# Attention inside a four-part kernel: scores and turned probabilities share four PSUM banks, and a pair's maxima and Exps are written side by side

## The chip, the core and the metric

The program runs on one NeuronCore of a Trainium2 chip. Its engines work through separate queues, each in its own written order, and meet only in semaphores: TensorE (PE, matmuls and transposes), VectorE (DVE), ScalarE (ACT), GpSimd (POOL) and SyncE (SP, which issues transfers). The metric is the device time of one execution in microseconds (us); lower is better.

## The reference, cut to what matters

Eight sequences of 512 tokens with 256 features pass a layer of attention gated by a mixture of 64 experts, and then a layer of a selective state-space model (SSM) gated by a forest of eight binary trees.

```
x = X                                            # 8 x 512 x 256
xn = layernorm(x)
s = attention(xn)          # 16 heads of 64, 4 key/value groups, softmax over 512 keys, Wpost, plus xn
g = silu(experts(xn))      # top 8 of 64 experts
x = x + s * g
xn = layernorm(x)
s = selective_ssm(xn)      # 512 channels x 16 states, scan over 512 tokens
g = silu(trees(xn))
x = x + s * g
```

The change is in `attention`: for each head `raw = Q K^T`, `attn = softmax(raw)`, `A = attn V`.

## The kernel before, in words

**One order for all engines.** The function `in_order` walks through the whole program once for each engine and calls the same steps in the same order; each engine's class writes only its own part of a step, with its waits. So a step is a row in five queues, and an engine may run ahead of the others until a semaphore holds it. The attention and the trees are a "filler": their steps are dealt out between the steps of the leading work (routing, table of slots, experts, then the SSM). In the SSM stage one SSM step (`ssm_step` and `ssm_mid`; one of 16 states of one of four blocks of 128 channels) gets about two attention steps. An SSM step is: POOL makes the input product (L1661), ACT the decay as an Exp (L1160), DVE the scan (L1536), then DVE (L1541) or POOL (L1667) multiplies by C, and POOL adds pairs to the sum by a transfer (L1677). POOL also gathers the experts' rows of the next sequence (L1639).

**One attention step.** A sequence takes 64 steps n, one for each of 16 heads times 4 tiles of 128 queries; step m = n is head j = m % 2 of a pair of heads, so steps n and n + 1 (n even) are one "pair": the same queries for two heads. For one m the work is, in order: scores on PE (one 128x512 matmul into a bank of PSUM, L1779), the row maximum on DVE (L1252), the Exp with a row sum on ACT into SBUF (`Pr`, L1043), four transposes on PE back into a bank of PSUM (`turn_p`, L1786), a copy on ACT into SBUF (`PT`, L1025), and, for both heads of a pair at once, the product with V on PE (`values`, L1798). The same steps hold, now and then, the next pair's Q product and the next group's K product (L1739, copied by ACT at L1011 and L1006) and the spread of the row sums' inverses (L1806, copied at L1032). These three borrow the "spare" score bank. DVE then scales (L1265), and after the last pair `att_post` multiplies by Wpost.

**What sets the order.** Before, scores use a ring of three banks (0 to 2) and every turned tile uses bank 3. At step n PE writes first `turn_p(n - 3)`, then, for n even, both scores of the pair n, n + 1; for n odd the products or the spread, and `values(n - 5)`. DVE writes the maximum of n - 1. ACT writes the copy of n - 3 and the Exp of n - 1. The waits: `turn_p` waits for the copy of the tile before it (`att_pt`), since both use bank 3; the scores of a pair wait for the Exp of n - 2 (`att_exp`), which frees the bank of n + 1; products and spread wait for an Exp too.

## Time and profile before

| | |
|---|---|
| three runs | 2688.45 us median (2687.07 to 2696.65) |
| the profiled execution | 2689.84 us, its span from first to last instruction 2687.7 us |
| mean granted clock of TensorE | 0.945 of full speed |
| attention of sequence 0 | about 48 to 266 us, beside routing and the table of slots |
| attention of sequence 1 | about 300 to 672 us, beside the table's end, the experts and the first gathers |
| attention of sequences 2 to 7 | 818-990, 1097-1266, 1374-1542, 1642-1809, 1914-2093 and 2198-2378 us, beside the SSM |
| between them and at the end | trees, the Wpost product, and 310 us of SSM without attention |

Times in the views are us from the span's start. "Busy" of an engine leaves out waiting; a wait is put down to the instruction that ended it.

### The profile page before, as it was taken

What the parts mean: (1) busy time and instruction counts of PE and PEld (TensorE: products, weight loads), DVE (VectorE), ACT (ScalarE), POOL (GpSimd) and SP (SyncE); (2) the same over time, 40 slices, a digit from 0 to 9 for tenths busy, and PEclk for the clock granted to TensorE, in tenths of its full rate; (3) what the DMA queues carried; (4) which work ended last, traced back from release to release, by engine and by line L of the source; (5) the groups of instructions that cost most, each with busy time, mean ns of one, the idle gap of its engine ahead of it and who ended that gap; (6) DMA issues with size and microseconds to landing.
All of it is one profiled execution on the core that took longest, in us unless ns stands there. A gap on an engine that the chain in (4) does not pass through costs nothing.

```text
span 2687.7 us, 38166 instructions
## 1 busy us (share of the span) xinstructions
PE 2259.2 (84%) x13155; PEld 1413.0 (53%) x13192; DVE 1847.3 (69%) x2832; ACT 1772.0 (66%) x3282; POOL 1737.7 (65%) x1416
## 2 busy tenths in 40 slices
PE   5777989999688989888989898989889979988761
PEld 4444567775454556445655465456445645554441
DVE  5778555543347876786667767776677666879888
ACT  3556633446278777878677867786778668756862
POOL 1000255416768898878798789887977797656566
PEclk9888989999899999999999999999999989999895
DMA  4000278874566667655764485447534854477776
GB/s 160 24 20 5 89 192 235 233 207 82 92 133 124 119 148 167 121 106 111 173 121 98 102 187 114 96 108 178 113 80 88 189 111 90 87 163 165 177 168 152
DMA packets 282033, 344.50 MB, mean 128 GB/s; under 512 B 66160, under 2 KB 211505, under 8 KB 281841
## 3 DMA queue, kind: packets, MB, share of 16 engines
q0 software_dynamic: 84080, 175.67, 35.0%
q1 hardware_dynamic: 175248, 144.83, 18.7%
q10 hardware_dynamic: 22512, 21.57, 2.4%
q8 instruction: 105, 1.72, 0.3%
q14 instruction: 88, 0.71, 0.1%
HBM read 198.26 MB, written 26.80 MB: 84 GB/s over the span
## 4 chain that ended last, share of the span: by engine, by line
POOL 27%; issue 15%; PE 15%; ACT 8%; DVE 7%; DMA 1%; POOLq 0%; another core or an unknown queue 0%; DVEq 0%; ACTq 0%
POOL arena L1661 11%; POOL acc_sb L1639 8%; POOL arena L1667 4%; POOL arena L1677 4%; DVE bank L1536 3%; PE bank L1944 2%; PE bank L1913 2%; PE bank L1786 2%; PE bank L1739 2%; PE bank L1779 2%; DMA x<-in_X 1%; PE bank L1798 1%; ACT bank L1160 1%; PE bank L1836 1%; ACT Pr L1043 1%
## 5 line engine op out<-in xcount | busy, mean ns | idle before, releaser
L1661 POOL TENSOR_TENSOR arena<-arena 128x512 f32<-128x512 f32 x512 | 872.6, 1781 | 17.1 <-DVE arena L1527 17.1
L1252 DVE TENSOR_REDUCE negmax<-bank 128x1 f32<-128x512 f32 x512 | 341.0, 681 | 260.7 <-PE bank L1779 260.2
L1639 POOL DMA_INDIRECT acc_sb<-ybuf,slot_idx x256 | 421.0, 1645 | 126.1 <-DMA ybuf<-arena 61.4
L1160 ACT ACTIVATE bank<-arena,A_sb 128x512 f32<-128x512 f32 x512 | 353.1, 694 | 160.4 <-DVE arena L1541 134.3
L1667 POOL TENSOR_TENSOR arena<-arena 128x512 f32<-128x512 f32 x192 | 295.6, 1540 | 230.9 <-DVE arena L1536 230.4
L1536 DVE TENSOR_TENSOR_SCAN bank<-bank,arena 128x512 f32<-128x512 f32 x320 | 390.4, 1220 | 73.9 <-ACT bank L1160 39.3
L1043 ACT ACTIVATE Pr<-bank,negmax 128x512 f32<-128x512 f32 x512 | 359.5, 702 | 115.6 <-DVE negmax L1252 115.4
L1786 PE MATMUL bank<-ident,Pr 128*128 128x128 f32 x2048 | 341.0, 291 | 70.5 <-ACT PT L1025 70.0
L1025 ACT COPY PT<-bank 128x512 f32<-128x512 f32 x512 | 304.1, 594 | 142.2 <-PE bank L1786 127.4
L1786 PEld LDWEIGHTS bank<-ident,Pr 128*128 128x128 f32 x2048 | 229.3, 145 | 309.3 <-ACT PT L1025 179.5
L1677 POOL DMA_DIRECT2D arena<-arena x255 | 279.7, 1097 | 121.5 <-DVE arena L1541 121.2
L1779 PE MATMUL bank<-Kp,Qp 64*128 64x512 f32 x1024 | 302.7, 669 | 60.6 <-ACT Pr L1043 54.7
L1798 PE MATMUL bank<-PT,V_sb 128*64 128x128 f32 x4096 | 285.9, 283 | 4.4 <-ACT PT L1025 2.4
L1798 PEld LDWEIGHTS bank<-PT,V_sb 128*64 128x64 f32 x4096 | 223.2, 139 | 98.8 <-issue 92.8
L1536 DVE TENSOR_TENSOR_SCAN arena<-bank,arena 128x512 f32<-128x512 f32 x192 | 232.8, 1212 | 37.7 <-ACT bank L1160 26.2
L1541 DVE TENSOR_TENSOR arena<-bank,arena 128x512 f32<-128x512 f32 x320 | 221.3, 691 | 11.0
L1630 POOL DMA_INDIRECT arena<-rows,arena x128 | 128.9, 1007 | 113.5 <-DVE arena L1444 57.3
L1779 PEld LDWEIGHTS bank<-Kp,Qp 64*128 64x128 f32 x1024 | 80.1, 191 | 115.6 <-ACT Pr L1043 81.8
L1889 PE MATMUL bank<-arena 128*128 128x256 f32 x512 | 126.4, 390 | 12.4 <-DVE arena L1466 12.4
L1836 PE MATMUL bank<-Wpost_sb,AT 128*128 128x256 f32 x512 | 118.8, 392 | 18.9 <-DVE AT L1265 18.2
L1739 PE MATMUL bank<-xaT,Wq_sb 128*128 128x512 f32 x256 | 126.8, 619 | 7.6 <-ACT Pr L1043 7.2
L1836 PEld LDWEIGHTS bank<-Wpost_sb,AT 128*128 128x128 f32 x512 | 99.7, 197 | 36.5 <-DVE AT L1265 19.7
(215 smaller groups left out, 3710.9 us busy)
## 6 DMA issues: line engine op xcount, KB each, us to landing
arena<-arena POOLq DMA_DIRECT2D x255, 512.0 KB, 5.3
arena<-bc_dram SPq DMA_DIRECT2D x256, 256.0 KB, 3.8
ybuf<-arena ACTq DMA_DIRECT2D x64, 256.0 KB, 4.6
arena<-in_w_gate SPq DMA_DIRECT2D x64, 128.0 KB, 3.0
arena<-in_w_up SPq DMA_DIRECT2D x64, 128.0 KB, 4.2
arena<-in_w_down SPq DMA_DIRECT2D x64, 128.0 KB, 4.9
arena<-in_X SPq DMA_DIRECT2D x8, 512.0 KB, 8.4
s_sb<-in_X SPq DMA_DIRECT2D x8, 512.0 KB, 6.4
```

Of the source, the lines that this page charges most:

```text
L1025: act.copy(PT[:, m % RING_P, :, :].rearrange("p a b -> p (a b)"), bank[PROBT][:, :]).then_inc(att_pt, 1)
L1043: act.activation(Pr[:, m % RING_P, :], bank[m % RING_S_ATT][:, :], ACT.Exp, bias=negmax[:, m % RING_STAT:m % RING_STAT + 1], accum_out=row ...
L1160: act.activation(bank[DECAY[g % 2]][:, :], dt_sb[:, size_slot(b, cb), :], ACT.Exp, scale=A_sb[:, cb, n:n + 1]).then_inc(ssm_decay, 1)
L1252: dve.tensor_reduce(negmax[:, m % RING_STAT:m % RING_STAT + 1], bank[m % RING_S_ATT][:, :], AX.X, ALU.max, negate=True).then_inc(att_max, 1)
L1536: dve.tensor_tensor_scan(v if c_by_pool(m) else decay, decay, v, 0.0, ALU.mult, ALU.add).then_inc(ssm_scan, 1)
L1639: pool.indirect_dma_start(acc_sb[:, i, :], None, ybuf, bass.IndirectOffsetOnAxis(ap=slot_idx[:, b * TILES + i, k:k + 1], axis=0), bounds_c ...
L1661: pool.tensor_tensor(st_sb[:, g % RING_S, :], u_sb[:, size_slot(b, cb), :], B_sb[:, load % RING_BC, :], ALU.mult).then_inc(ssm_input, 1)
L1667: pool.tensor_tensor(v, v, C_sb[:, load % RING_BC, :], ALU.mult).then_inc(ssm_c_pool, 1)
L1677: pool.dma_start(whole(xy[:, b % 2, cb - PAIR_CB + 1:cb + 1, :]), whole(st_sb[:, first:first + PAIR_CB, :]), accum_op=ALU.add).then_inc(ss ...
L1779: pe.matmul(bank[m % RING_S_ATT][:, :], Qp[own, p % 2, i * P:(i + 1) * P], Kp[own, p // 2 % 2, :], start=True, stop=True).then_inc(att_sco ...
L1786: ins = pe.transpose(bank[PROBT][:, c * P:(c + 1) * P], Pr[:, m % RING_P, c * P:(c + 1) * P], ident[:, :])
L1798: ins = pe.matmul(bank[AV][j * HD:(j + 1) * HD, i * P:(i + 1) * P], V_sb[:, c, g * HD:(g + 1) * HD], PT[:, (m + j) % RING_P, c, :], start= ...
```

## The change

It has three parts. The ring of score banks grows from three to four, and `turn_p(m)` transposes the tile's probabilities back into the bank that held its scores, so bank 3 is no longer a bank for turned tiles alone. `LAG_T` goes from 3 to 2, and at an even step PE writes the scores of the pair ahead of `turn_p`. DVE writes the maxima of n - 1 and n together at odd n, and ACT both Exps, with the copies of products, spread and inverses around them. A bank is now free for new scores when its turned tile has been copied (`att_pt`), not when its Exp is done (`att_exp`); products and spread wait for `att_pt` likewise. What each instruction computes stays the same.

```diff
-RING_S_ATT, RING_P, RING_STAT = 3, 4, 4
+RING_S_ATT, RING_P, RING_STAT = 4, 4, 4
-LAG_EXP, LAG_T, LAG_AV, LAG_RAN = 1, 3, 4, 5
+LAG_T, LAG_AV, LAG_RAN = 2, 4, 5
...
 ACT
+            def copy_turned(self, b, m):
...
-                    act.copy(PT[:, m % RING_P, :, :].rearrange("p a b -> p (a b)"), bank[PROBT][:, :]).then_inc(att_pt, 1)
+                    act.copy(PT[:, m % RING_P, :, :].rearrange("p a b -> p (a b)"), bank[m % RING_S_ATT][:, :]).then_inc(att_pt, 1)
+            def att_step(self, b, n):
+                self.copy_turned(b, n - LAG_T)
+                if n % 2 == 0:
+                    return
                 p, at = n // PAIR_STEPS, n % PAIR_STEPS
...
+                self.exponent(b, n - 1)
+                if at == K_AT and p + 1 < PAIRS and p % 2:
+                    self.copy_k(b, (p + 1) // 2, spare(n))
                 if at == Q_AT and p + 1 < PAIRS:
                     self.copy_q(b, p + 1, spare(n))
-                m = n - LAG_EXP
+                self.exponent(b, n)
...
 DVE
             def att_step(self, b, n):
-                m = n - LAG_EXP
-                if 0 <= m < ATT_STEPS:
+                for m in (n - 1, n) if n % 2 and n < ATT_STEPS else ():
                     w.wait_ge(att_scored, b * ATT_STEPS + m + 1)
...
 PE
+            def spare_free(self, b, n):
+                w.wait_ge(att_pt, b * ATT_STEPS + min(n - RING_S_ATT + 2, ATT_STEPS))
             def product_q(self, b, p, n):
-                w.wait_ge(att_exp, b * ATT_STEPS + n - 1)
+                self.spare_free(b, n)
...
             def score(self, b, n):
-                if n + 1 >= RING_S_ATT:
-                    w.wait_ge(att_exp, b * ATT_STEPS + n + 1 - RING_S_ATT + 1)
+                if n >= RING_S_ATT:
+                    w.wait_ge(att_pt, b * ATT_STEPS + n + 1 - RING_S_ATT + 1)
...
             def turn_p(self, b, m):
                 w.wait_ge(att_exp, b * ATT_STEPS + m + 1)
-                w.wait_ge(att_pt, b * ATT_STEPS + m)
-                w.wait_ge(att_v, 2 * (b + 1))
                 for c in range(TILES):
-                    ins = pe.transpose(bank[PROBT][:, c * P:(c + 1) * P], Pr[:, m % RING_P, c * P:(c + 1) * P], ident[:, :])
+                    ins = pe.transpose(bank[m % RING_S_ATT][:, c * P:(c + 1) * P], Pr[:, m % RING_P, c * P:(c + 1) * P], ident[:, :])
...
             def att_step(self, b, n):
+                if n % 2 == 0 and n < ATT_STEPS:
+                    self.score(b, n)
                 if 0 <= n - LAG_T < ATT_STEPS:
                     self.turn_p(b, n - LAG_T)
                 if n % 2 == 0:
-                    if n < ATT_STEPS:
-                        self.score(b, n)
                     return
```

On TensorE, this is the stretch of sequence 3 from just behind a Q product to the next K product, before (bank3 takes turned tiles, bank0 to bank2 scores, bank4 the products with V; L1779 scores, L1786 turned tiles):

```order
L1786 MATMUL bank3<-ident,Pr 128x128 [waits att_pt]
L1786 MATMUL bank3<-ident,Pr 128x128 x3
L1779 MATMUL bank1<-Kp,Qp 128x512 [waits att_q,att_exp]
L1779 MATMUL bank2<-Kp,Qp 128x512
L1786 MATMUL bank3<-ident,Pr 128x128 [waits att_pt]
L1786 MATMUL bank3<-ident,Pr 128x128 x3
L1798 MATMUL bank4<-PT,V_sb 64x128 x8
L1786 MATMUL bank3<-ident,Pr 128x128 [waits att_pt,att_exp]
L1786 MATMUL bank3<-ident,Pr 128x128 x3
L1779 MATMUL bank0<-Kp,Qp 128x512 [waits att_exp]
L1779 MATMUL bank1<-Kp,Qp 128x512
```

The same place on TensorE in the changed kernel (L1784 scores, L1789 turned tiles, L1801 products with V):

```order
L1784 MATMUL bank2<-Kp,Qp 128x512 [waits att_q,att_pt]
L1784 MATMUL bank3<-Kp,Qp 128x512
L1789 MATMUL bank0<-ident,Pr 128x128 [waits att_exp]
L1789 MATMUL bank0<-ident,Pr 128x128 x3
L1789 MATMUL bank1<-ident,Pr 128x128 [waits att_exp]
L1789 MATMUL bank1<-ident,Pr 128x128 x3
L1801 MATMUL bank4<-PT,V_sb 64x128 x8
L1784 MATMUL bank0<-Kp,Qp 128x512 [waits att_pt]
L1784 MATMUL bank1<-Kp,Qp 128x512
```

The scores have moved ahead of both turned tiles and wait for a copy, where they waited for an Exp; the turned tiles wait for their Exp, where they waited for a copy.

On ScalarE, this is the same place, from the copy of Q to the copy of K, before (bank6 and bank7 hold the SSM's decays, bank5 its other products):

```order
L1011 COPY Qp<-bank1 128x512 [waits att_scored,att_qmm]
L1043 ACTIVATE Pr,rowsum<-bank2,negmax 128x512 [waits att_max]
L1160 ACTIVATE bank7<-arena,A_sb 128x512 [waits ssm_c_dve]
L1106 ACTIVATE arena<-bank5,chan_sb 128x512 [waits ssm_in]
L1025 COPY PT<-bank3 128x512 [waits att_turned]
L1043 ACTIVATE Pr,rowsum<-bank0,negmax 128x512 [waits att_max]
L1160 ACTIVATE bank6<-arena,A_sb 128x512 [waits ssm_scan]
L1025 COPY PT<-bank3 128x512 [waits att_av,att_turned]
L1043 ACTIVATE Pr,rowsum<-bank1,negmax 128x512 [waits att_max]
L1025 COPY PT<-bank3 128x512 [waits att_turned]
L1043 ACTIVATE Pr,rowsum<-bank2,negmax 128x512 [waits att_max]
```

And in the changed kernel (L1055 Exps, L1024 copies of turned tiles, L1167 decays):

```order
L1055 ACTIVATE Pr,rowsum<-bank0,negmax 128x512 [waits att_max]
L1011 COPY Qp<-bank2 128x512 [waits att_scored,att_qmm]
L1055 ACTIVATE Pr,rowsum<-bank1,negmax 128x512 [waits att_max]
L1167 ACTIVATE bank7<-arena,A_sb 128x512 [waits ssm_c_dve]
L1113 ACTIVATE arena<-bank5,chan_sb 128x512 [waits ssm_in]
L1024 COPY PT<-bank0 128x512 [waits att_av,att_turned]
L1167 ACTIVATE bank6<-arena,A_sb 128x512 [waits ssm_scan]
L1024 COPY PT<-bank1 128x512 [waits att_turned]
L1055 ACTIVATE Pr,rowsum<-bank2,negmax 128x512 [waits att_max]
L1055 ACTIVATE Pr,rowsum<-bank3,negmax 128x512 [waits att_max]
```

Copies and Exps stood in turn; now both copies come first and both Exps behind them, the copy of Q stands between the Exps, and a decay of the SSM can stand between the two copies.

## Rows read from the trace of the kernel before

**Rows 1.** Windows view, engines' busy time in four stretches.
```profile
core 0: us, PE busy (x) PEld busy (x) DVE busy (x) ACT busy (x) POOL busy (x), PEclk, DMA share, GB/s
85.00:241.00 156.00, 114.39 (x784) 69.59 (x787) 123.36 (x318) 82.97 (x174) 2.41 (x4) 0.87 0.05 16
615.00:672.00 57.00, 56.00 (x452) 33.87 (x452) 20.09 (x35) 42.98 (x99) 44.37 (x29) 1.00 0.54 87
...
1642.00:1809.00 167.00, 151.93 (x1014) 84.03 (x1016) 131.38 (x165) 136.91 (x291) 139.64 (x107) 0.98 0.47 100
...
2198.00:2378.00 180.00, 159.94 (x1036) 90.44 (x1036) 138.81 (x184) 136.67 (x290) 121.93 (x95) 0.95 0.44 98
```

**Rows 2.** Chain that ended last, 1642 to 1809 us, shares by line.
```profile
by line: issue 30.6%; POOL arena L1661 26.0%; POOL acc_sb L1639 22.3%; POOL arena L1667 12.1%; POOL arena L1677 9.2%; POOLq L71 0.3%; POOLq L1639 0.2%
```

**Rows 3.** Waits of PE, 818 to 2378 us: total us, times, longest.
```profile
PE bank L1786 <- ACT PT L1025: 65.9, 103, 2.6
PE bank L1779 <- ACT Pr L1043: 30.5, 24, 5.1
PE bank L1806 <- ACT Pr L1043: 12.8, 8, 2.7
...
PE bank L1739 <- ACT Pr L1043: 9.8, 7, 3.0
```

**Rows 4.** Waits of DVE, 818 to 2378 us.
```profile
DVE negmax L1252 <- PE bank L1779: 172.8, 117, 5.2
```

**Rows 5.** Waits of POOL, 818 to 2378 us.
```profile
POOL arena L1667 <- DVE arena L1536: 218.4, 84, 7.3
POOL arena L1677 <- DVE arena L1541: 36.0, 7, 9.0
```

**Rows 6.** Waits of ACT, 818 to 2378 us.
```profile
ACT Pr L1043 <- DVE negmax L1252: 50.3, 37, 4.9
...
ACT Qp L1011 <- PE bank L1739: 44.6, 43, 2.3
```

**Rows 7.** Waits of DVE, 85 to 241 us (beside routing).
```profile
DVE negmax L1252 <- PE bank L1779: 27.5, 11, 5.9
```

**Rows 8.** Timeline of PE, 1728 to 1731 us: start, us, instructions.
```profile
1727.93 1.13 PE L1779 MATMUL bank<-Kp,Qp 64*128 64x512 f32 x4
1728.99 0.66 PE L1786 MATMUL bank<-ident,Pr 128*128 128x128 f32 x4
1729.48 0.60 PE L1806 MATMUL bank<-ident,rowinv 128*128 128x128 f32 x4
1730.01 1.09 PE L1798 MATMUL bank<-PT,V_sb 128*64 128x128 f32 x16
```

**Rows 9.** Costliest groups of the page: busy us, mean ns, idle before.
```profile
L1160 ACT ACTIVATE bank<-arena,A_sb 128x512 f32<-128x512 f32 x512 | 353.1, 694 | 160.4 <-DVE arena L1541 134.3
...
L1043 ACT ACTIVATE Pr<-bank,negmax 128x512 f32<-128x512 f32 x512 | 359.5, 702 | 115.6 <-DVE negmax L1252 115.4
...
L1025 ACT COPY PT<-bank 128x512 f32<-128x512 f32 x512 | 304.1, 594 | 142.2 <-PE bank L1786 127.4
```

**Rows 10.** Timeline of ACT, 1712 to 1716 us: around a copy of Q.
```profile
1712.77 0.25 ACT L1043 ACTIVATION_READ_ACCUMULATOR Pr<-bank,negmax 128x1 f32 x1
1713.15 0.58 ACT L1025 COPY PT<-bank 128x512 f32<-128x512 f32 x1
1715.09 0.58 ACT L1011 COPY Qp<-bank 128x512 f32<-128x512 f32 x1 [1.35 <-PE bank L1739]
```

**Rows 11.** Timeline of ACT, 104 to 109 us.
```profile
104.76 1.28 ACT L1043 ACT_TABLE_LOAD   x1
106.06 0.69 ACT L1043 ACTIVATE Pr<-bank,negmax 128x512 f32<-128x512 f32 x1
```

**Rows 12.** Timelines of PE and DVE at the same place: scores, then their maximum.
```profile
106.89 1.13 PE L1779 MATMUL bank<-Kp,Qp 64*128 64x512 f32 x4 [1.15 <-ACT Pr L1043]
...
108.05 0.69 DVE L1252 TENSOR_REDUCE negmax<-bank 128x1 f32<-128x512 f32 x1 [2.14 <-PE bank L1779]
```

More of the change, by code:

```diff
@@ L622, in build_program @@
     bank = [ctx.enter_context(nc.psum_tensor(f"bank{i}", [P, SEQ], fp32)) for i in range(8)]
-    PROBT, AV, SIDE = 3, 4, 5
+    AV, SIDE = 4, 5
     K_LEAD, Q_LEAD = 0, 1
@@ L1024, in att_step @@
                     w.wait_ge(att_av, (place - RING_P) // 2 + 1 if m >= RING_P else b * ATT_STEPS // 2)
-                    act.copy(PT[:, m % RING_P, :, :].rearrange("p a b -> p (a b)"), bank[PROBT][:, :]).then_inc(att_pt, 1)
+                    act.copy(PT[:, m % RING_P, :, :].rearrange("p a b -> p (a b)"), bank[m % RING_S_ATT][:, :]).then_inc(att_pt, 1)
[3 more added lines that the diff above has]
+                    return
                 p, at = n // PAIR_STEPS, n % PAIR_STEPS
-                if at == K_AT and p + 1 < PAIRS and p % 2:
-                    self.copy_k(b, (p + 1) // 2, spare(n))
                 if at == SPREAD_AT and p >= 1:
@@ L1032, in att_step, with exponent @@
                     act.copy(inv_bc[:, :], bank[spare(n)][:, :]).then_inc(att_invbc, 1)
+                self.exponent(b, n - 1)
+                if at == K_AT and p + 1 < PAIRS and p % 2:
+                    self.copy_k(b, (p + 1) // 2, spare(n))
                 if at == Q_AT and p + 1 < PAIRS:
                     self.copy_q(b, p + 1, spare(n))
-                m = n - LAG_EXP
+                self.exponent(b, n)
+                if at == 1 and p >= 1:
+                    w.wait_ge(att_rec, PAIRS * b + p)
+                    w.wait_ge(att_invmm, PAIRS * b + p - 1)
+                    act.copy(rowinv[:, :, :], wide(rowrec[:, :], [[1, PAIR_STEPS], [0, HD]])).then_inc(att_inv, 1)
+            def exponent(self, b, m):
                 if 0 <= m < ATT_STEPS:
@@ L1044, in att_step @@
                                    accum_out=rowsum[:, p % 2, 2 * i + j:2 * i + j + 1]).then_inc(att_exp, 1)
-                p, at = n // PAIR_STEPS, n % PAIR_STEPS
-                if at == 1 and p >= 1:
-                    w.wait_ge(att_rec, PAIRS * b + p)
-                    w.wait_ge(att_invmm, PAIRS * b + p - 1)
-                    act.copy(rowinv[:, :, :], wide(rowrec[:, :], [[1, PAIR_STEPS], [0, HD]])).then_inc(att_inv, 1)
             def exp_step(self, n):
@@ L1714, in att_begin @@
                 w.wait_ge(att_norm, 2 * (b + 1))
-                w.wait_ge(att_exp, ATT_STEPS * b)
+                w.wait_ge(att_pt, ATT_STEPS * b)
                 w.wait_ge(pool_const, 2)
@@ L1751, in att_lead @@
                 w.wait_ge(att_xT, 2 * (b + 1))
-                w.wait_ge(att_exp, b * ATT_STEPS)
                 if j == 0:
@@ L1770, in score @@
                     p, i, j = att_place(m)
-                    if m >= RING_S_ATT:
-                        w.wait_ge(att_exp, b * ATT_STEPS + m - RING_S_ATT + 1)
-                    else:
-                        w.wait_ge(att_v, 2 * b + 1 if m < 2 else 2 * (b + 1))
-                        w.wait_ge(att_exp, b * ATT_STEPS)
+                    if 2 <= m < RING_S_ATT:
+                        w.wait_ge(att_v, 2 * b + m - 1)
                     w.wait_ge(att_q, PAIRS * b + p + 1)
@@ L1803, in spread @@
                 w.wait_ge(att_inv, PAIRS * b + p + 1)
-                w.wait_ge(att_exp, b * ATT_STEPS + min(n - 1, ATT_STEPS))
+                self.spare_free(b, n)
                 for i in range(TILES):
@@ L1831, in att_post @@
                 w.wait_ge(att_at, HEADS // 2 * (b + 1))
-                w.wait_ge(att_exp, ATT_STEPS * (b + 1))
+                w.wait_ge(att_pt, ATT_STEPS * (b + 1))
                 w.wait_ge(att_invbc, PAIRS * (b + 1))
@@ L1902, in tree_begin @@
                 w.wait_ge(x1_norm, 2 * (b + 1))
-                w.wait_ge(att_exp, ATT_STEPS * attended(b))
+                w.wait_ge(att_pt, ATT_STEPS * attended(b))
                 w.wait_ge(tree_act, 2 * TREES * b)
```

4 lines of the change are left out of this document (1 added, 3 removed).

## The prediction

> **What bounds the kernel now.** I read the windows first, then the chain that ended last, then the waits of each engine, and last the timelines.
>
> The windows show no single full engine where attention runs beside the SSM. From 1642 to 1809 us TensorE is busy 151.9 of 167 us, GpSimd 139.6, ScalarE 136.9 and VectorE 131.4; from 2198 to 2378 us TensorE 159.9 of 180 [rows 1]. So TensorE comes nearest to full, at about 90%, and what is left is waiting. That TensorE can do better shows from 615 to 672 us, where it is busy 56.0 of 57 us [rows 1].
>
> The chain from 1642 to 1809 us runs through GpSimd alone, with 30.6% "issue" [rows 2]. I don't take this as GpSimd being full: it waited 218.4 us in 84 waits for VectorE's scan (L1667) and 36.0 us for VectorE's product (L1677) over the six stretches [rows 5], and VectorE waited 172.8 us in 117 waits for scores on TensorE [rows 4]. The queues are in order, so a maximum that waits for scores holds up the scan written behind it, and that holds GpSimd.
>
> TensorE's own waits between 818 and 2378 us that belong to attention are four: turned tiles for the copy out of bank 3, 65.9 us; scores for an Exp, 30.5; the spread, 12.8; the products, 9.8 [rows 3]. Together 119.0 us.
>
> In the first stage, 85 to 241 us, VectorE leads (123.4 of 156 us busy [rows 1]) and waits 27.5 us in 11 waits for scores [rows 7]. One such wait shows the cause: the Exp is preceded by a table load of 1.28 us and takes 0.69; the scores waited 1.15 us for it, and the maximum 2.14 us for the scores [rows 11, 12].
>
> Elsewhere (experts, trees, the last 310 us) the change has no instruction, or TensorE is full already (615 to 672 us); I cost it at nothing there.
>
> **What the change removes.** All four waits of rows 3 lose their cause: consecutive tiles turn into different banks, and scores, products and spread no longer wait for an Exp. In ScalarE's queue the copy that now frees the scores stands ahead of the pair's two Exps, so scores are let go about one Exp and its accumulator read earlier, 0.70 + 0.25 us [rows 9, 10]. No instruction is added or dropped, and no transfer or queue of SyncE or GpSimd is touched.
>
> **What it adds.** The trace of before shows none of the new waits, so I bound each by rows; a pair of steps occurs 32 times in a sequence, 192 times in the six.
> - *Products and spread for a copy.* At step n they wait for the copy of tile n - 3. That copy (0.59 us, rows 9) runs beside the turning of tile n - 2 (0.66, rows 8). Bounds: nothing, and one copy, 0.59. I take 0.15 for the handing over, as the copy and the turning are nearly equal: 17 of them in a sequence (7 Q, 3 K, 7 spreads beside others), 102 in all, 15 us.
> - *Scores for a copy.* From the end of the second turned tile PE has the V product, 1.09 us [rows 8], before the next pair's scores. ScalarE needs one copy, 0.59, and where a decay stands between the two copies, as the order shows, 0.69 more [rows 9]: 1.28 us plus a handing over, so some 0.35 late. Where a product or spread stands in between it is covered. That leaves about 90 pairs; with a decay in between in half of them, 45 x 0.35 = 16 us. Bounds: 0 and 192 x 0.35 = 67.
> - *Turned tiles for their Exp.* PE has both scores (1.13 us) and the first turned tile (0.66) to do [rows 8] while ScalarE does two Exps and one accumulator read, 2 x 0.70 + 0.25 = 1.65 us [rows 9, 10]; so with maxima in time nothing is left over. Exps waited 50.3 us for maxima [rows 6]; half of that reaching PE is 25 us. Bounds: 0 and the whole 50.
> - *The maxima side by side.* Both scores of a pair are one burst on PE, so the second maximum waits for nothing more; a scan behind them stands 0.69 us later at some steps and earlier at others. I cost it at nothing; the cover is that POOL runs steps ahead, and if that is gone it is the third case below.
> - *The copy of Q between the Exps.* It stood ahead of its Exp and waited 44.6 us for products in 43 waits [rows 6], as in the row with 1.35 us [rows 10]; now one Exp fills that time. ScalarE gains, the end does not by itself.
>
> **The sum.** SSM stretches: 119 - (15 + 16 + 25) = 63 us off TensorE. Not all of it can arrive: scans wait for other things too. As 172.8 of the 254.4 us that GpSimd waited for VectorE (218.4 + 36.0) have a counterpart in VectorE waiting for scores [rows 4, 5], I let two thirds pass: 42 us. First stage: half of the 27.5 us [rows 7], since scores then wait for a copy and not for a table load with an Exp: 14 us. Together 56 us off the profiled execution's own 2689.84 us: 2634 us. The median run is 1.4 us below that execution, so 2633 us, 2.1% less. By the bounds of the additions the gain lies between two thirds of 119 - 60 - 67 - 50, that is below zero, and 119 + 27.
>
> **A rule beside it.** Bank 3 as the only bank for turned tiles shows as 65.9 us of waiting [rows 3]. The Trainium skill, Perfetto Trace Analysis, section Matmuls, says that independent groups of matmuls should rotate through different PSUM banks so that the evacuation of one overlaps the next. The trace agrees as to bank 3; taken alone it would give back the 65.9 us and 2624 us. It leaves out that here the rotation is paid for with the scores' own banks, which now stay taken until the copy; hence the second item above.
>
> **Rivals.**
> 1. *More: the waits go and nothing takes their place* (additions near their lower bounds). For it: ScalarE and VectorE are busy under 83% [rows 1]. Then 119 us and most of the 27.5 go: 2560 to 2590 us. Against it: the decay between the copies.
> 2. *No change to speak of: the SSM's own chain keeps the pace.* GpSimd alone fills the chain in rows 2; if its 30.6% "issue" is its own and not waiting, TensorE's time turns into waiting for the next SSM step, and only the first stage's 14 us stay: 2675 us. Against it are the 84 waits for the scan [rows 5].
> 3. *Slower: Exp, turn, copy become one serial loop.* Each pair runs E, E, turn, copy, and only then the next Exp pair; if ScalarE is the slower one, the second turned tile starts after the second Exp, and PE stands for one Exp with its read in each pair: 0.95 x 192 = 182 us in place of 119, so 63 more, and no gain in the first stage: 2753 us. It decides where the new waits pass 119 / 192 = 0.62 us in a pair. For it: waits of scores for Exps were few (24, rows 3) while turned tiles had slack of three steps, which is now two. Against it: ScalarE idles 30 of 167 us [rows 1].
>
> **How the numbers follow.** The forecast (2594 to 2664 us) has 0.52, rival 1 0.12, rival 2 0.20, rival 3 0.16. A measurement of this kernel tells about 0.5%, 13 us, from no change. Faster: the forecast, rival 1 and a third of rival 2, 0.71. Within 0.5%: the rest of rival 2 and the mild end of rival 3, 0.16. Slower: 0.13. The range 2578 to 2702 us leaves out about 0.05 of rival 1 and 0.13 of rival 3.
>
> **What would show it.** Right: in the waits of PE, turned tiles for the copy and scores for an Exp are gone; in their place stand turned tiles for an Exp, and scores, products and spread for a copy, some 56 us over the six stretches; VectorE's 172.8 us for scores fall by a third or more; GpSimd's 254 us fall; each of the six stretches is 5 to 10 us shorter, and routing ends some 14 us earlier. Wrong: PE's new waits near or above 119 us (rival 3), or PE waiting less while GpSimd's chain and the stretches keep their length (rival 2).

## The result and the profile after

| | us, median (range) | ratio to before, 95% interval |
|---|---|---|
| before, four runs | 2688.07 (2687.07 to 2696.65) | |
| changed | 2667.31 (2662.33 to 2669.73) | 0.9914 (0.9901 to 0.9927) |

The change gives 21 us, 0.9%. The forecast was 55 us; the time fell, as forecast, and lies inside the range, but by much less. The profiled execution took 2662.33 us, with a span of 2660.2.

The windows view after, in the stretches that answer to [rows 1] (attention of sequences 5 and 7 now stands at 1626.5 and 2177.5 us):

```profile
85.00:241.00 156.00, 114.32 (x793) 71.40 (x798) 124.99 (x321) 82.92 (x173) 3.37 (x6) 0.86 0.06 19
...
1626.50:1790.00 163.50, 145.31 (x992) 82.44 (x993) 132.35 (x165) 136.26 (x289) 138.09 (x107) 0.99 0.48 100
2177.50:2349.00 171.50, 150.36 (x1016) 87.68 (x1016) 134.33 (x182) 136.11 (x289) 121.00 (x94) 0.98 0.45 98
```

The two stretches are 3.5 and 8.5 us shorter. But TensorE's busy time fell by 6.6 and 9.6 us in them, so TensorE stands even a little longer than before, 18.2 against 15.1 us and 21.1 against 20.1.

Where the 27.5 us between the two spans were gained can be read from the timelines, taking a sequence's attention from its first scores to its last product with V. The six sequences beside the SSM are 24.5 us shorter together (1055.2 to 1030.7; each by 0.3 to 8.9), and what lies between them is 3.8 longer. Sequence 1, beside the experts, is 6.8 us shorter (298.5 to 672.8 before, 299.0 to 666.5 after). Sequence 0 and the end gave nothing.

Its waits after, from 811 to 2348 us, answer to [rows 3]:

```profile
PE bank L1784 <- ACT PT L1024: 42.6, 44, 4.7
PE bank L1809 <- ACT PT L1024: 26.1, 34, 3.6
PE bank L1789 <- ACT Pr L1055: 25.9, 15, 3.4
PE bank L1745 <- ACT PT L1024: 15.7, 46, 1.0
PE bank L1784 <- ACT Qp L1011: 10.9, 10, 2.2
...
PE bank L1784 <- ACT inv_bc L1035: 6.8, 9, 2.0
...
PE bank L1784 <- ACT Kp L1006: 2.7, 3, 1.4
```

All four waits of [rows 3] are gone, 119 us. The seven shown here make 130.7 us (one of them, scores for a copy of Q, was there before with 3.2 us; the rest is new): scores for a copy (42.6), spread and products for a copy (26.1 + 15.7 = 41.8), turned tiles for an Exp (25.9), and scores that wait until the copies of Q, the inverses or K leave a borrowed bank (20.4).

The waits of DVE, POOL and ACT in the same stretch answer to [rows 4 to 6]:

```profile
DVE negmax L1258 <- PE bank L1784: 136.6, 91, 4.7
...
POOL arena L1673 <- DVE arena L1542: 203.5, 81, 7.9
...
POOL arena L1683 <- DVE arena L1547: 30.1, 7, 6.1
...
ACT PT L1024 <- PE bank L1789: 132.9, 116, 5.0
...
ACT Pr L1055 <- DVE negmax L1258: 32.4, 23, 3.5
...
ACT Qp L1011 <- PE bank L1745: 10.4, 27, 0.9
```

DVE waits 36 us less for scores and ACT 34 us less for Q products, yet GpSimd's 254 us fell by 21 only. What ACT gained at the Q products it lost again in front of its copies: it waits 37 us longer for turned tiles, as the same view of before (818 to 2378 us) shows:

```profile
ACT PT L1025 <- PE bank L1786: 95.6, 77, 4.8
```

Where TensorE got faster shows in its costliest group over the whole run, turned tiles in the changed kernel:

```profile
L1789 PE MATMUL bank<-ident,Pr 128*128 128x128 f32 x2048 | 308.4, 289 | 48.7 <-ACT Pr L1055 48.4
```

Before, the same 2048 transposes (L1786) were busy 341.0 us. The timeline of PE after, beside a K product and a spread:

```profile
1642.62 1.13 PE L1784 MATMUL bank<-Kp,Qp 64*128 64x512 f32 x4
1643.67 1.09 PE L1789 MATMUL bank<-ident,Pr 128*128 128x128 f32 x8
1645.44 1.98 PE L1745 MATMUL bank<-xaT,Wk_sb 128*128 128x512 f32 x4 [0.67 <-ACT PT L1024]
1647.36 1.09 PE L1801 MATMUL bank<-PT,V_sb 128*64 128x128 f32 x16
```

Two turned tiles side by side take 1.09 us, where one alone took 0.66 in [rows 8]; and right behind them stands a new wait, 0.67 us.

### The profile page after: what moved, and what is told of

The parts are those of the page before. It is cut to its first block, busy times and chain, and to the rows that moved or that the text cites. A ratio compares the mean times of both kernels' runs of the same rounds, so it can differ in the third digit from the quotient of the medians.

```text
span 2660.2 us, 38038 instructions
## 1 busy us (share of the span) xinstructions
PE 2227.6 (84%) x13155; PEld 1413.0 (53%) x13192; DVE 1854.1 (70%) x2832; ACT 1771.1 (67%) x3282; POOL 1738.2 (65%) x1416
## 4 chain that ended last, share of the span: by engine, by line
POOL 21%; PE 19%; issue 13%; ACT 11%; DVE 8%; DMA 1%; another core or an unknown queue 0%; POOLq 0%; DVEq 0%; ACTq 0%
POOL arena L1667 8%; POOL acc_sb L1645 6%; DVE bank L1542 3%; POOL arena L1673 3%; POOL arena L1683 3%; PE bank L1784 3%; PE bank L1745 2%; PE bank L1801 2%; PE bank L1947 2%; ACT PT L1024 2%; PE bank L1789 2%; PE bank L1916 2%; ACT bank L1167 2%; PE bank L1839 2%; ACT Pr L1055 1%
## 5 line engine op out<-in xcount | busy, mean ns | idle before, releaser
L1258 DVE TENSOR_REDUCE negmax<-bank 128x1 f32<-128x512 f32 x512 | 328.6, 683 | 212.9 <-PE bank L1784 211.9
L1167 ACT ACTIVATE bank<-arena,A_sb 128x512 f32<-128x512 f32 x512 | 354.3, 696 | 166.5 <-DVE arena L1547 138.4
L1024 ACT COPY PT<-bank 128x512 f32<-128x512 f32 x512 | 297.5, 592 | 202.1 <-PE bank L1789 193.9
L1055 ACT ACTIVATE Pr<-bank,negmax 128x512 f32<-128x512 f32 x512 | 353.5, 701 | 94.9 <-DVE negmax L1258 94.5
L1784 PE MATMUL bank<-Kp,Qp 64*128 64x512 f32 x1024 | 304.5, 659 | 88.4 <-ACT PT L1024 43.7
L1789 PEld LDWEIGHTS bank<-ident,Pr 128*128 128x128 f32 x2048 | 231.9, 146 | 274.8 <-ACT Pr L1055 214.8
L1789 PE MATMUL bank<-ident,Pr 128*128 128x128 f32 x2048 | 308.4, 289 | 48.7 <-ACT Pr L1055 48.4
L1801 PE MATMUL bank<-PT,V_sb 128*64 128x128 f32 x4096 | 285.0, 282 | 2.6 <-DVE AT L1271 2.6
L1801 PEld LDWEIGHTS bank<-PT,V_sb 128*64 128x64 f32 x4096 | 222.4, 138 | 95.0 <-issue 89.8
L1542 DVE TENSOR_TENSOR_SCAN arena<-bank,arena 128x512 f32<-128x512 f32 x192 | 232.5, 1211 | 39.5 <-ACT bank L1167 27.5
L1784 PEld LDWEIGHTS bank<-Kp,Qp 64*128 64x128 f32 x1024 | 84.3, 190 | 159.0 <-issue 83.4
L1839 PE MATMUL bank<-Wpost_sb,AT 128*128 128x256 f32 x512 | 120.4, 395 | 21.7 <-DVE AT L1271 18.7
L1839 PEld LDWEIGHTS bank<-Wpost_sb,AT 128*128 128x128 f32 x512 | 100.4, 198 | 40.3 <-DVE AT L1271 20.4
```

What stands on the lines that cost most here:

```text
L1024: act.copy(PT[:, m % RING_P, :, :].rearrange("p a b -> p (a b)"), bank[m % RING_S_ATT][:, :]).then_inc(att_pt, 1)
L1055: act.activation(Pr[:, m % RING_P, :], bank[m % RING_S_ATT][:, :], ACT.Exp, bias=negmax[:, m % RING_STAT:m % RING_STAT + 1], accum_out=row ...
L1167: act.activation(bank[DECAY[g % 2]][:, :], dt_sb[:, size_slot(b, cb), :], ACT.Exp, scale=A_sb[:, cb, n:n + 1]).then_inc(ssm_decay, 1)
L1258: dve.tensor_reduce(negmax[:, m % RING_STAT:m % RING_STAT + 1], bank[m % RING_S_ATT][:, :], AX.X, ALU.max, negate=True).then_inc(att_max, 1)
L1542: dve.tensor_tensor_scan(v if c_by_pool(m) else decay, decay, v, 0.0, ALU.mult, ALU.add).then_inc(ssm_scan, 1)
L1784: pe.matmul(bank[m % RING_S_ATT][:, :], Qp[own, p % 2, i * P:(i + 1) * P], Kp[own, p // 2 % 2, :], start=True, stop=True).then_inc(att_sco ...
```

## The experiments

All times are medians; each ratio is to runs of the kernel before that were taken together with the experiment. `...` marks code that is left out.

**Pairs alone.** The kernel before, with only the maxima and the Exps in pairs:

```diff
 DVE
+                for m in (n - 1, n) if n % 2 and n < ATT_STEPS else ():
...
 ACT, odd n; bank[PROBT] and LAG_T = 3 stay
+                self.exponent(b, n - 1)
...
+                    self.copy_k(b, (p + 1) // 2, spare(n))
...
+                    self.copy_q(b, p + 1, spare(n))
+                self.exponent(b, n)
```

> The kernel before (three score banks, bank 3 for all turned tiles, its old order on TensorE and its old waits) with one part of the change: both maxima and both Exps of a pair stand together at the odd step. Three theories of where the change's 21 us came from. Packing: TensorE is busy less because the two turned tiles of a pair stand side by side in its order (a turned tile is followed 0.49 us later by another one, but 0.59 us later by scores); the waits gave nothing. By it this kernel stays at 2688 us, give or take 8, and TensorE's busy time at 2259. Waits: the four banks let go waits that reach the end; also 2688 here. Pairs: the two maxima and Exps side by side save turns between DVE and ACT; by it 2665 to 2675 us here.

Measured: 2669.51 us, 0.9937 (0.9924 to 0.9950). So most of the gain needs no fourth bank; the packing and the waits theory, which both said 2688 here, are wrong as put.

**Banks alone.** The changed kernel with maxima and Exps one at a step, and the copies of K and Q ahead of the Exp again:

```diff
-                for m in (n - 1, n) if n % 2 and n < ATT_STEPS else ():
+                m = n - LAG_EXP
+                if 0 <= m < ATT_STEPS:
...
-                self.exponent(b, n - 1)
...
-                self.exponent(b, n)
+                self.exponent(b, n - LAG_EXP)
```

> The changed kernel with its four banks, its waits and its order on TensorE, but maxima and Exps one at each step as before. Packing: TensorE's order is that of the changed kernel, so 2667 us, give or take 8, with TensorE busy some 2228 us. Waits: scores wait for copies as in the changed kernel, also about 2667. Pairs: the gain is lost, 2685 us or more.

Measured: 2857.99 us, 1.0636 (1.0622 to 1.0649), far above the 2667 of packing and waits, and 170 us above the least that pairs said. Its waits of PE from 800 to 2550 us:

```profile
PE bank L1787 <- ACT Pr L1052: 256.0, 182, 4.3
```

Its timeline of PE at one pair, and that of ACT at the same place:

```profile
1763.02 0.66 PE L1787 MATMUL bank<-ident,Pr 128*128 128x128 f32 x4
1765.04 0.66 PE L1787 MATMUL bank<-ident,Pr 128*128 128x128 f32 x4 [1.35 <-ACT Pr L1052]
```
```profile
1763.72 0.58 ACT L1024 COPY PT<-bank 128x512 f32<-128x512 f32 x1
1764.20 0.69 ACT L1052 ACTIVATE Pr<-bank,negmax 128x512 f32<-128x512 f32 x1
1764.78 0.20 ACT L1052 ACTIVATION_READ_ACCUMULATOR Pr<-bank,negmax 128x1 f32 x1
```

The first turned tile ends at 1763.68, its copy starts at 1763.72, the Exp behind the copy at 1764.20, and the second turned tile, which waits for this Exp, at 1765.04: 2.02 us from tile to tile here, and 182 such waits of 1.4 us on average. This is a serial loop of the kind of the prediction's third rival, with one Exp in it and not two. To see whose order makes it:

**Banks, maxima in pairs.** The same with the maxima in pairs again, the Exps still one to a step:

```diff
-                m = n - LAG_EXP
-                if 0 <= m < ATT_STEPS:
+                for m in (n - 1, n) if n % 2 and n < ATT_STEPS else ():
```

> The four banks with maxima and Exps one to a step took 2858 us: there a copy, the Exp written behind it and the second turned tile that waits for this Exp follow one another, 2.0 us from one turned tile to the next. Here the maxima stand in pairs, the Exps still one to a step. If it is ACT's order of copy and Exp that makes this loop, nothing is gained: 2840 to 2865 us, with turned tiles waiting 200 us or more for Exps. If late maxima made it: 2665 to 2700 us.

Measured: 2849.37 us, 1.0585 (1.0565 to 1.0606). Turned tiles still wait 250.4 us for Exps (800 to 2600). This kernel differs from the changed one on ACT alone, so the loop is ACT's order of copy and Exp, and the paired Exps are what the four banks need as the change has them.

**Scores behind.**

```diff
-                if n % 2 == 0 and n < ATT_STEPS:
-                    self.score(b, n)
                 if 0 <= n - LAG_T < ATT_STEPS:
                     self.turn_p(b, n - LAG_T)
                 if n % 2 == 0:
+                    if n < ATT_STEPS:
+                        self.score(b, n)
```

> The changed kernel with one thing moved on TensorE: at an even step the scores stand behind the turned tile instead of ahead of it, so that the two turned tiles of a pair are no longer neighbours; banks, waits and the other engines' order stay. Packing: TensorE's busy time over the whole run goes back up by 20 to 35 us from 2228, and the time to 2680 to 2690 us. Waits: the scores come one turned tile later, which covers their wait for the copy (42.6 us in the changed kernel), so the time falls to 2650 to 2662 us.

Measured: 2674.25 us, 0.9946 (0.9929 to 0.9964). TensorE's busy time went up by 18.7 us, to 2246.3, and the time by some 7: the direction of packing, with both numbers below its range. But the waits moved too: over the whole run turned tiles wait 161.5 us for Exps, 48.7 in the changed kernel, and scores no longer wait for copies. So that the 7 us are lost packing is not shown.

**Four probes of what "pairs" is.** Each takes the kernel before, or pairs alone, and moves one thing.

```diff
 copies behind: ACT of before, Exp first
-                    self.copy_k(...)   # and copy_q, ahead of the Exp
+                    self.copy_k(...)   # and copy_q, behind it
 maxima pair: DVE of before
-                m = n - LAG_EXP
-                if 0 <= m < ATT_STEPS:
+                for m in (n - 1, n) if n % 2 and n < ATT_STEPS else ():
 pairs, copies first: ACT of pairs alone
-                self.exponent(b, n - 1)      # ahead of copy_k and copy_q
+                self.exponent(b, n - 1)      # behind them
 maxima not late: DVE of before
-                m = n - LAG_EXP
+                m = n
```

> The kernel before with one thing moved on ACT: the copies of the Q and K products stand behind the Exp of their step instead of ahead of it; maxima and Exps stay one to a step. Pairs alone gave 2669.5 us against 2686. Theory copies: that gain came from ACT no longer standing for the Q and K products (44.9 and 19.6 us of waiting before, 14.9 and 10.3 with pairs alone); by it this kernel takes 2668 to 2675 us. Rival, maxima: it came from DVE's order, and this kernel takes 2682 to 2690. Rival, Exps: it came from ACT doing two Exps in a row; also 2682 to 2690.

Measured: 2691.77 us, 1.0013 (1.0003 to 1.0023). The place of the copies alone gives nothing; the time is 2 us above the range of both rivals.

> The kernel before with one thing changed on DVE: the maxima of n - 1 and n both stand at odd n; ACT keeps one Exp to a step and its copies ahead of it. Maxima: 2668 to 2675 us. Copies, or Exps: 2682 to 2690 us, and DVE's waits for scores stay near 173 us over the six stretches.

Measured: 2665.39 us, 0.9921 (0.9908 to 0.9935). One line on DVE gives all that the whole change gives. DVE's waits for scores barely move (163.9 us from 811 to 2350, against 172.8). What moves are waits of PE and of ACT, here from 800 to 2350 us:

```profile
PE bank L1785 <- ACT PT L1025: 63.2, 95, 3.9
PE bank L1778 <- ACT Pr L1043: 34.0, 25, 3.9
```
```profile
ACT Pr L1043 <- DVE negmax L1251: 25.8, 20, 3.7
```

Exps wait 25.8 us for maxima, half of the 50.3 in [rows 6], and products and spread wait for no Exp any more (22.6 us in [rows 3]). The timeline of DVE before, at one pair:

```profile
1655.03 0.69 DVE L1252 TENSOR_REDUCE negmax<-bank 128x1 f32<-128x512 f32 x1
1656.09 1.22 DVE L1536 TENSOR_TENSOR_SCAN arena<-bank,arena 128x512 f32<-128x512 f32 x1 [0.37 <-POOL arena L1661]
1657.23 0.67 DVE L1252 TENSOR_REDUCE negmax<-bank 128x1 f32<-128x512 f32 x1
```

And with the maxima in pairs:

```profile
1658.05 1.29 DVE L1251 TENSOR_REDUCE negmax<-bank 128x1 f32<-128x512 f32 x2 [0.33 <-PE bank L1778]
1659.26 1.21 DVE L1535 TENSOR_TENSOR_SCAN arena<-bank,arena 128x512 f32<-128x512 f32 x1
```

Before, a scan and its wait for GpSimd stood between two maxima whose scores had come together: 2.20 us from the first to the second. Now it stands behind both. Over the 192 pairs of the six sequences, a scan stood between the two maxima in 115 before and in none now. The odd head's maximum started 2.51 us after its scores ended and now starts 1.11 after; its Exp came 5.26 us after them and now 4.98 (means, read from the two traces). DVE's own work did not become less: its busy time is 1847.3 us before and 1851.8 here.

> Pairs alone (both maxima and both Exps together, all else as before), but with the copies of Q and K ahead of both Exps instead of between them. Copies: the gain is lost, 2682 to 2690 us, and ACT's wait for Q products is back at 40 us or more. Maxima, or Exps: 2666 to 2674 us, as pairs alone.

Measured: 2685.24 us, 0.9989 (0.9978 to 0.9999). This is the side of the copies, with ACT waiting 47.1 us for Q products. Against the maxima pair, pairing the Exps behind these copies takes 20 us back, turned tiles waiting 103.7 us for a copy (both waits 811 to 2350); with the copies of Q and K between the Exps, as in pairs alone, 16 of them are saved.

> The kernel before with each maximum on DVE at its own step: still one to a step, but that of the odd head at the odd step, where the pair of maxima stood, instead of one step and often one scan later; that of the even head at the even step. With the maxima in pairs the kernel took 2665.4 us against 2688.7. Theory lateness: the odd head's maximum stood behind a scan, so its Exp, and the products and the spread that wait for it, came late; by it 2660 to 2672 us here. Rival, side by side: two maxima next to each other save something on DVE; by it 2684 to 2692 us here. Third: the even head's maximum now waits for scores that are still to be written and holds up a scan; 2695 us or more.

Measured: 2706.59 us, 1.0063 (1.0050 to 1.0076), the third theory's side. DVE's waits for scores, from 800 to 2420 us:

```profile
DVE negmax L1252 <- PE bank L1779: 249.5, 140, 5.5
```

DVE now stands for scores for 249.5 us against 172.8. But the edit did not make the odd head's maximum early: in the trace it still starts 2.24 us after its scores (2.51 before) and behind a scan in 108 of 192 pairs. Both maxima moved a step, and the scan between them stayed. So lateness isn't separated from standing side by side.

**Copies together.** The changed kernel, with both turned tiles and both copies at the even step:

```diff
 PE, even n, behind the scores
+                    for m in (n - 2, n - 1):
+                        if 0 <= m < ATT_STEPS:
+                            self.turn_p(b, m)
 ACT, even n
+                    self.copy_turned(b, n - 2)
+                    self.copy_turned(b, n - 1)
```

> The changed kernel with both turned tiles of a pair at the even step, right behind the scores, and both their copies at the even step on ACT, so that no decay of the SSM stands between the copies; the Exps keep the odd step. Waits: scores for a copy fall from 42.6 us to under 15 and products and spread for a copy from 41.8 to under 30, and the time falls by 15 to 30 us, to 2637 to 2652. Packing (waits do not reach the end): the same waits fall, but the time stays within 8 us of 2667.

Measured: 2655.65 us, 0.9887 (0.9873 to 0.9901), between the two theories' ranges. Waits of PE, 800 to 2350 us:

```profile
PE bank L1790 <- ACT Pr L1056: 41.6, 39, 3.4
PE bank L1810 <- ACT PT L1024: 23.6, 34, 3.3
PE bank L1746 <- ACT PT L1024: 14.7, 42, 0.8
PE bank L1785 <- ACT Qp L1011: 13.4, 12, 2.2
PE bank L1785 <- ACT PT L1024: 11.0, 11, 2.7
```

Scores for a copy fell by 32 us, as expected; half of that came back as turned tiles waiting for Exps (41.6 against 25.9), and products and spread kept nearly all of theirs (38.3, where under 30 was expected). Three variants of it:

```diff
 copies together, first: ACT, odd n
-                self.exponent(b, n - 1)      # ahead of copy_k and copy_q
+                self.exponent(b, n - 1)      # behind them
 maxima at once: DVE
-                for m in (n - 1, n) if n % 2 and n < ATT_STEPS else ():
+                for m in (n, n + 1) if n % 2 == 0 and n < ATT_STEPS else ():
 second bank
-        return (n + 1) % RING_S_ATT
+        return score_bank(2 * (n // 2 - 1))
+    def score_bank(m):
+        k = m // 2
+        return k % 2 * 2 + (m + k // 2) % 2
...
+                    self.values(b, n - 1 - LAG_AV, 0)     # ahead of products and spread
-                    self.values(b, n - 1 - LAG_AV)
+                    self.values(b, n - 1 - LAG_AV, 1)     # behind them
```

> The version with both turned tiles and both their copies at the even step (2655.65 us), with the copies of Q and K ahead of both Exps. Scores wait there 13.4 us for the Q copy on TensorE; copies first takes most of that away but makes ACT wait for the products. If scores waiting for these copies reach the end, 2640 to 2650 us; if ACT's wait in front of its Exps costs as much, 2652 to 2668 us.

Measured: 2656.43 us, 0.9878 (0.9863 to 0.9893): no difference.

> The version with turned tiles and copies together at the even step (2655.65 us), with both maxima on DVE at that even step too, right behind the step's scores, where they stood at the odd step. If late maxima are what still holds the turned tiles for their Exps (41.6 us there), these fall to under 20 and the time to 2635 to 2648 us. Rival: DVE then waits for the scores instead (121.9 us of such waits now), holds up its scans, and the time is 2655 to 2690 us.

Measured: 2681.50 us, 0.9971 (0.9959 to 0.9982): the rival. Turned tiles still waited 36.1 us for Exps, and DVE 212.7 us for scores (800 to 2380).

> The version with turned tiles and copies together, with two things more: the two heads of every other round swap banks, so that the products and the spread borrow the bank of the next pair's second scores (its first scores no longer wait for their copy), and the product with V is cut in two around them, so that they come half a V product (0.51 us) later, when the copy that frees their bank is done. If these holdings reach the end, spread and products for a copy (38 us) and scores for a Q copy (13) fall to under 15 together and the time to 2620 to 2645 us. If not, or if the copies of the products are then late for the second scores, 2650 to 2665 us.

Measured: 2665.91 us, 0.9905 (0.9889 to 0.9922). The waits it aimed at fell, in the waits of PE from 800 to 2380 us:

```profile
PE bank L1796 <- ACT Pr L1061: 45.4, 41, 3.3
...
PE bank L1817 <- ACT PT L1029: 9.4, 10, 2.7
PE bank L1791 <- ACT Qp L1016: 8.7, 10, 2.2
...
PE bank L1751 <- ACT PT L1029: 2.1, 7, 0.4
```

Products wait 2.1 us, and of the 51.7 us of the three waits 20.2 stay; but the kernel is slower than without it. TensorE has more to do here: it is busy 2302.2 us, against 2230.8 with copies together. The products with V, cut in two, went from 285.4 to 321.4 us, and the scores, between which the waits for the copies now stand, from 306.9 to 339.8. No run parts the two cuts.

**What sets the pace: half of one engine's work left out.** Each takes the changed kernel and cuts one operation of one engine.

```diff
 half values (PE)
-                for c in range(TILES):
+                for c in range(0, TILES, 2):
...
 half maxima (DVE)
-  bank[m % RING_S_ATT][:, :], AX.X, ALU.max, negate=True)
+  bank[m % RING_S_ATT][:, 0:SEQ // 2], AX.X, ALU.max, negate=True)
 half copies (ACT)
+                    k = TILES if place < RING_P else TILES // 2
+                    act.copy(PT[:, m % RING_P, 0:k, :]..., bank[m % RING_S_ATT][:, 0:k * P])
 half C (POOL)
-  pool.tensor_tensor(v, v, C_sb[:, load % RING_BC, :], ALU.mult)
+  pool.tensor_tensor(v[:, 0:SEQ // 2], v[:, 0:SEQ // 2], C_sb[:, load % RING_BC, 0:SEQ // 2], ALU.mult)
```

> The changed kernel with half of the product with V left out (two of the four blocks of 128 keys). A pair's product takes 1.02 us on TensorE from start to start, so 0.51 us are taken off 192 times in the six stretches, 98 us. How much of TensorE's time reaches the end there? If TensorE sets the pace, 90 us or more: 2570 us or less. By the prediction's two thirds, 65 us: about 2600. If the SSM's other engines set it, under 30 us: 2640 or more.

> The changed kernel with each maximum taken over 256 of the 512 keys only (the other half is left out of the maximum, of nothing else). A maximum takes 0.68 us; about 0.3 us are taken off it, 384 times in the stretch of the six sequences, some 120 us of DVE. If DVE sets the pace, or the time from scores to Exp does: 2560 to 2610 us. If GpSimd does, 2645 to 2665.

> The changed kernel with half of each copy of a turned tile left out (256 of 512 columns, all but the first four). A copy takes 0.59 us; about 0.25 us are taken off it, 384 times, some 100 us of ACT, and banks come free sooner. If ACT, or the holding of the banks, sets the pace: 2570 to 2610 us. If GpSimd does, 2645 to 2665.

> The changed kernel with half of GpSimd's product with C left out (256 of 512 columns). It takes 1.56 us; some 0.75 us are taken off it, about 190 times, 140 us of GpSimd. If the SSM's chain through GpSimd sets the pace, as the second rival of the prediction has it: 2540 to 2600 us. If GpSimd only waits for the others: 2650 to 2670.

The page's busy times of the whole run, of the changed kernel and then of the four in this order:

```profile
PE 2227.6 (84%) x13155; PEld 1413.0 (53%) x13192; DVE 1854.1 (70%) x2832; ACT 1771.1 (67%) x3282; POOL 1738.2 (65%) x1416
```
```profile
PE 2144.4 (81%) x11107; PEld 1312.8 (50%) x11144; DVE 1855.7 (70%) x2832; ACT 1768.6 (67%) x3282; POOL 1737.0 (66%) x1416
```
```profile
PE 2229.9 (84%) x13192; PEld 1414.6 (53%) x13192; DVE 1717.1 (65%) x2832; ACT 1768.6 (67%) x3282; POOL 1736.3 (66%) x1416
```
```profile
PE 2231.1 (85%) x13192; PEld 1414.1 (54%) x13192; DVE 1857.6 (71%) x2832; ACT 1669.5 (64%) x3282; POOL 1737.8 (66%) x1416
```
```profile
PE 2237.7 (84%) x13192; PEld 1418.1 (54%) x13192; DVE 1837.8 (69%) x2832; ACT 1769.8 (67%) x3282; POOL 1634.2 (62%) x1416
```

| | off the engine | time, us | ratio to before | off the time | passed on |
|---|---|---|---|---|---|
| half values | TensorE 83.2 | 2650.59 | 0.9860 (0.9842 to 0.9878) | 16.7 | 0.20 |
| half maxima | DVE 137.0 | 2650.38 | 0.9845 (0.9829 to 0.9862) | 16.9 | 0.12 |
| half copies | ACT 101.6 | 2620.76 | 0.9741 (0.9725 to 0.9758) | 46.6 | 0.46 |
| half C | GpSimd 104.0 | 2652.10 | 0.9852 (0.9836 to 0.9868) | 15.2 | 0.15 |

("Off the time" is against the changed kernel's 2667.31; the last column divides it by the first.) Each ratio is known to about 5 us either way, so 0.20, 0.12 and 0.15 are not told apart; 0.46 stands out. The 83.2 us of half values are what is left of more: the products with V themselves went from 285.0 to 173.2 us, 111.8 less, while the rest of TensorE's work took longer, at a granted clock of 0.938 against 0.949. By that count the share is 0.15, and the lower clock may have cost part of the gain.

No engine alone sets the pace. Half values took the theory of little, half maxima the side that points to GpSimd, and half C the side that says GpSimd only waits; half copies lies between its two ranges, nearer to that of ACT or the banks. So most of what one engine gives up is taken back as waiting for the others. ACT counts most; its copies also free the banks, and the two aren't separated here.

**Fewer C products on GpSimd.** Copies together, with a fourth and then half of GpSimd's C products given to DVE:

```diff
-        return g % 2 == 0 and g // SCAN < NB - 2
+        return g % 8 in (0, 2, 4) and g // SCAN < NB - 2     # a fourth; then g % 4 == 0, half
```

> The version with turned tiles and copies together (2655.65 us), with every fourth of GpSimd's C products given to DVE: GpSimd loses about 48 of them (75 us) and DVE gains as many of 0.69 us (33 us). If GpSimd's load sets the pace, 2600 to 2640 us; if DVE's does, 2665 to 2690.

Measured: 2647.15 us, 0.9848 (0.9829 to 0.9867), between the two ranges, nearer to that of GpSimd's load.

> The version with turned tiles and copies together, with half of GpSimd's C products given to DVE (a fourth of them gave 2647 us, some 8 less): GpSimd loses some 96 (150 us), DVE gains as many of 0.69 us (66 us). If GpSimd's load still counts: 2632 to 2643 us. If DVE is then as tight: 2645 to 2665 us.

Measured: 2645.97 us, 0.9839 (0.9818 to 0.9859). That is on the side on which DVE has become as tight. GpSimd lost 123.7 us of busy time and DVE gained 56.8 against copies together, for 9.7 us; the second half of that brought 1. It is the fastest kernel here that leaves nothing out, 21 us below the changed one.

## Why the prediction was wrong

**"All four waits of rows 3 lose their cause": right, and worth little.** They are gone, but the net 63 us off TensorE did not come: 119 us of waits gave way to 130.7. Scores, which were to be let go earlier, waited 42.6 us for copies where they had waited 30.5 for Exps. By the prediction's own items:
- *Turned tiles for their Exp* were put at 25 us and measured 25.9. That it came so near is luck as far as the runs show: it was to be half of 50.3 us of Exps waiting for maxima, and these waited 32.4.
- *Products and spread for a copy* were put at 102 x 0.15 = 15 and measured 41.8, in 80 waits. In 55 of them ScalarE began the copy within 0.15 us of the end of the turned tile, and these make 15.2 us. In the other 25 ScalarE was not yet done with what is written ahead of the copy, mostly work of the SSM, and these make 26.6 us. The prediction let the copy run beside the second turning, as if ScalarE were always free for it.
- *Scores for a copy* were put at 16 and measured 42.6, inside the bound of 67. Their number was right, 44 waits where 45 were counted, but each is 0.97 us and not 0.35. Ahead of the late copy stood a decay in 26 of them (22.6 us) and other work of the SSM or a layer norm in 16 (18.7 us), which the sum did not hold.
- *Scores behind the copies of Q, K and the inverses* were not priced: 20.4 us. The copies of Q and K now stand behind the pair's first Exp.

These numbers are counted in the trace of the changed kernel. On ScalarE, this is the case of the K product above that waited 0.67 us; the first of its two turned tiles begins at 1643.67:

```profile
1644.13 0.78 ACT L1113 ACTIVATE arena<-bank,chan_sb 128x512 f32<-128x512 f32 x1
1644.79 0.60 ACT L1024 COPY PT<-bank 128x512 f32<-128x512 f32 x1
```

The copy came only behind an instruction of the SSM (L1113). So the step that failed first is the price of what the change adds: it took ScalarE's copies as coming at once, or behind one decay at most.

**"I let two thirds pass": a second wrong step.** The changed kernel does not test it by itself, since no net time came off TensorE's waits. Half values puts the share of TensorE's time that reaches the end at 0.15 to 0.20 on the whole run; if a wait taken away counts like work taken away, even the 63 us would have given some 10 to 13. I read the comparison of waits (172.8 of 254.4) as a share of the gain; it says only who waited last.

**"The maxima side by side ... I cost it at nothing": a term as large as the whole gain.** This line alone takes the kernel to 0.9921, against 0.9914 with everything. I looked at the scan that would come 0.69 us later and not at the maximum that had stood behind the scan. That this lateness is the reason is read from the timelines and from the Exps' waits, 50.3 to 25.8 us, and is not shown apart: the attempt (maxima not late) left the odd maximum behind the scan.

**"Elsewhere ... I cost it at nothing": wrong for sequence 1.** It is 6.8 us shorter beside the experts. So of the forecast's 42 us in the SSM's part some 21 came, of the first stage's 14 none, and 7 came where none were expected.

**The rest of the change (four banks, paired Exps, TensorE's new order) gives nothing on top of that that can be measured**: 2665.39 with the maxima in pairs, 2667.31 with all. What happened shows in TensorE's whole run: with the maxima in pairs it is busy 2258.7 of a span of 2662.6 us, so it stands 403.9; in the changed kernel 2227.6 of 2660.2, so 432.6. The page's busy times with the maxima in pairs:

```profile
PE 2258.7 (85%) x13155; PEld 1414.4 (53%) x13192; DVE 1851.8 (70%) x2832; ACT 1771.5 (67%) x3282; POOL 1739.3 (65%) x1416
```

The turned tiles side by side saved 31 us of busy time, and waiting took 29 back. With scores behind (neighbours apart again) the busy time goes part of the way back.

**"ScalarE gains, the end does not by itself": right** for the copy of Q (copies behind, 1.0013). With paired Exps and three score banks, though, its place between them is worth 16 us; with copies together it is worth nothing (2656.43 against 2655.65).

**First stage, 14 us: did not come.** In the waits of DVE and ACT beside routing, 85 to 241 us, and one of PE, which answer to [rows 7]:

```profile
DVE negmax L1258 <- PE bank L1784: 19.8, 10, 6.0
DVE AT L1271 <- PE bank L1801: 6.7, 4, 3.4
...
ACT Pr L1055 <- DVE negmax L1258: 44.4, 11, 13.2
...
PE bank L1784 <- ACT Kp L1006: 16.2, 2, 12.0
```

DVE did 1.6 us more work in the same 156 us. Its maxima wait 7.7 us less, and its scaling of `AT` 3.3 more (3.4 before). New are scores that wait up to 12.0 us for a copy of K, which now stands behind an Exp, while an Exp waits up to 13.2 for a maximum. The timelines show these two as one event. VectorE worked for routing and its table of slots from 122.81 to 137.58 us, and both maxima of the pair stood behind that; then came the Exp (138.30, after its 13.2 us), the copy of K (138.98) and the scores (139.71, after their 12.0 us).

**The rivals.** The second (TensorE's gain turns into waiting) was nearest in what happened, but not by its mechanism: what TensorE waits for now is ScalarE's copies, and GpSimd does not hold the pace; half C passes on 0.15. The third's loop is real, and banks alone shows it at 2858 us; the paired Exps keep the changed kernel out of it. Of the "wrong" signs named, one was there: new waits above 119 us. Of the "right" ones, VectorE's wait for scores fell by a fifth (172.8 to 136.6), where a third was named. That the time still fell goes with the maxima in pairs, which give as much without any of the new waits.

**The rule on rotating banks** (the Trainium skill, Perfetto Trace Analysis, section Matmuls) agrees with the trace as to the wait, 65.9 us to nothing. That the time would follow, 2624 us, no run here bears out.

**Still open:** what share of the gain of the maxima in pairs is the earlier odd maximum and what the two standing together; and how much of what passes on from ScalarE is its time and how much the banks that its copies free.

## What to carry to other kernels

Before a removed wait is turned into time, ask what share of that engine's time reaches the end at all, and measure it: leave half of one operation out on each engine. Where four in-order queues hand work round, the share here was 0.12 to 0.46, and no view of waits gives it. When a wait is to end with a copy, ask what else is written ahead of that copy on its engine: here 68 of the 84 us of new waits for these copies stood behind such work. And look between the instructions of one kind on an engine that is not full: one maximum moved ahead of a scan was worth as much as a new bank scheme. A bank that is held longer for one use is taken from all others that borrow it, so price each borrower.

## What the hardware showed that I had not expected

Where TensorE did not wait, a group of four 128x128 transposes let the next such group start 0.49 us later, but scores 0.59 us later. The first is in [rows 8] (1728.99 to 1729.48); the second in another place of PE's timeline before:

```profile
1658.30 0.66 PE L1786 MATMUL bank<-ident,Pr 128*128 128x128 f32 x4
1658.89 1.13 PE L1779 MATMUL bank<-Kp,Qp 64*128 64x512 f32 x4
```

So the transposes' busy time went from 341.0 to 308.4 us over the run, with none dropped. That it is the order shows in scores behind, where the two tiles of a pair are apart again: 345.9 us. TensorE's whole busy time rose by 18.7 us with it, half of that difference.
